# Attention and mixture-of-experts block on one core: smaller zero fills, fewer transfers for the row maxima, a shorter lead

## Chip, cores, metric

The kernel runs on one core of one Trainium2 chip. The metric is the device time of one launch in microseconds, as the median of several runs. A core has five engines with queues of their own: TensorE (PE; weight loads are shown as PEld), VectorE (DVE), ScalarE (ACT), GpSimd (POOL) and SyncE (SP), which here only issues DMA transfers.

## What is computed

The reference, cut to what matters:

```python
mod = (silu(c) @ wmod).reshape(4, 6, 1, -1)          # 4 batches, 6 rows of 128
sa, ca, ga, sb, cb, gb = ...                         # ga, gb kept at |g| >= 0.25
h = layernorm(x) * (1 + ca) + sa                     # x: (4, 512, 128)
x = x + ga * attention(h, Wq, Wk, Wv, Wo)
h = layernorm(x) * (1 + cb) + sb
x = x + gb * ffn(h, router_w, router_b, W, V, W_out)

# attention: 16 heads of 8
cov = (q - mean q) @ (k - mean k).T / 8
scores = cov + var(q)[:, None] * var(k)[None, :] / 8
out = softmax(scores) @ v;  return out @ Wo

# ffn: 8 experts, each token goes to its two best; hidden width 256
logits = h @ router_w.T + router_b
p = softmax(top-2 logits)
y[token] += p * ((h @ W[e]) * silu(h @ V[e])) @ W_out[e]
```

## The kernel before

Queries and keys are stacked in DRAM as bf16 parts that add up to float32 accuracy (`q_stack`, `k_stack`), 54 rows for a head, and are loaded from there into `q_op` and `k_op`. The attention works in 16 units: batch b = 0..3, group g = 0..3 of four heads; unit u = 4b + g. A unit has four steps t, one for a block of 128 tokens. All five engines run their own program, in order, and wait on semaphores.

In a step, TensorE makes the scores twice. `queries(n)` (L1340) gives scores with queries on the partitions for two heads and one block; VectorE reduces them to negative row maxima (`row_max`, L884, 128 of them). `keys` (L1355) gives the transposed scores, with the negative maximum added by two more rows of the operand, so that ScalarE can take exp straight away (L732, 256 of them). `values` (L1369) multiplies by v, and the row sums come from a column of ones.

The maxima have to be ready a unit ahead. TensorE transposes a unit's 16 columns of maxima (`maxima`, L1377) at the end of step t = 1 of the unit before; ScalarE rounds them to bf16 (`split_high`, L718), VectorE takes the rest (`split_low`, L890), and SyncE writes both parts into `q_op` with four transfers (`load_max`, L379: two halves of the partitions, two parts). The first key product of a unit waits for them. `LEAD` is the number of `queries` issued before the first key product; step s of the loop then issues `queries(2s + LEAD)` and the next one, and VectorE stands one maximum behind.

SyncE's order in a unit is: `load_max` of the next unit; in batch 0, unit 1, the zero fills; the stores of the stacks of a later batch; then, when all key products of the unit are made, the loads of the same group for the next batch (L370). The zero fills set the rows of unused expert slots (`slot_rows`, L408, two transfers) and of the two choices of each token (`choice_rows`, L411, two transfers). GpSimd waits for all four before it copies the values of batch 1 (L470).

The second half of a batch (output projection, residual, second layernorm, router, and the scatter of token rows into the experts' slots) is spread over the units of the next batch by hand. VectorE makes mean and variance, GpSimd the root and the shift (`roots`, L539 to L542), ScalarE normalises two of four token blocks (`scale_2`, L695) after the exps of step t = 3 of unit g = 1, VectorE the other two (L947), TensorE transposes them (`h2T`, L1403) at the end of step t = 0 of unit g = 2. GpSimd scatters the rows by 8 indirect transfers for a batch (L574). For the last batch this runs by itself after the attention, in two halves. `stay_warm` (L1295) issues transposes whose results nobody reads.

After the last scatter the slot rows are loaded in four pieces (L429), the experts run on them, GpSimd scatters the results to `choice_rows` (L603), and these are loaded, added and stored.

The unpacking of an operand's name in the rows: an output in a reused buffer has the name of the buffer, so that `sq` stands for the zeros and the result, `xn` for the empty rows, and `probs` for the loaded slot rows.

Of the kernel before, what the change touches and what calls it, by code (L numbers as in the profile page):

```python
# [24 lines left out]
ALU = mybir.AluOpType  # L25
# [3 lines left out]
P = 128  # L29
# [11 lines left out]
def adaln_moe_program(nc, x, wq, wk, wv, wo, router_w, router_b, w_up, v_gate, w_out, c, wmod, out):  # L41
# [28 lines left out]
    KS = MAX_ROW + 2  # L70
    LEAD = PT + 6
    PV_PIECES = 2
# [11 lines left out]
    with ExitStack() as ctx:  # L84
# [107 lines left out]
        sq_room = room(sq[:, :, :, :], "iws")  # L192
        FILL = 4 * S
        NCLEAR = 2 * N * E // (P * FILL)
# [28 lines left out]
        def key_bank(n):  # L223

            if n < LAST_Q:
# [7 lines left out]
        s_wqk = [sem(f"s_w{n}") for n in "qk"]  # L233
        s_clear = sem("s_clear")
        s_store = [sem(f"s_store{b}") for b in range(B)]
# [34 lines left out]
                             "h2_ok", "token_ok"))  # L270
        xn2_ok, xn2_act, shift2_ok = (sem(n) for n in ("xn2_ok", "xn2_act", "shift2_ok"))
        top_ok, topi_ok, chosen_ok, gap_ok, gexp_ok, den_ok, w1_ok, w2_ok, mask_ok, count_ok, carry_ok = (
# [55 lines left out]
        def _(sp):  # L328
# [44 lines left out]
            def load_max(b, g, i):  # L373

                sp.wait_ge(mpart_ok, b * G + (g + 1))
                for r in range(2):
                    for part in range(2):
                        row = r * HALF_ROWS + MAX_ROW + part
                        sp.dma_start(q_op[row:row + 1, g, :, :].rearrange("o h s -> o (h s)"),  # L379
                                     max_part[r * PT:(r + 1) * PT, i, part, :]).then_inc(s_mload[i], 16)  # L380

            for n in range(len(RUNS)):
                sp.wait_ge(part0_ok[0], n + 1)
                store_run(0, 0, n, False)
                sp.wait_ge(part0_ok[1], n + 1)
                store_run(0, 1, len(RUNS) - 1 - n, False)
# [10 lines left out]
            for b in range(B):  # L397
                for g in range(G):
                    if g < G - 1:
                        load_max(b, g + 1, (g + 1) % 2)  # L400
                    elif b < B - 1:
                        load_max(b + 1, 0, 0)
                    if (b, g) == (0, 1):

                        sp.wait_ge(empty_ok, 2)
                        er = slot_rows.rearrange("(a p k) r -> a p k r", a=NEMPTY, p=P)
                        for a in range(NEMPTY):
                            sp.dma_start(er[a], empty_rows[:, :, :]).then_inc(s_clear, 16)  # L408
                        zr = choice_rows.rearrange("(a p r) e -> a p (r e)", p=P, r=FILL // E)
                        for a in range(NCLEAR):  # L410
                            sp.dma_start(zr[a], zeros).then_inc(s_clear, 16)  # L411
                    if b < B - 1:
                        if g == 0:
                            sp.wait_ge(s_store[b + 1], 16 * 4 * len(RUNS))
                        elif g >= 2 and b + 2 < B:
                            store(b + 2, (g - 2,))
                        sp.wait_ge(key_mm, (b * G + (g + 1)) * (HU * TB))
                        load(b + 1, g)
                        if b == B - 2 and g > 0:

                            to, of = ((up_sb, w_up.rearrange("n e f -> e n f")), (gt_sb, v_gate.rearrange("n e f -> e n f")),
                                      (dn_sb, w_out.rearrange("n (f p) e -> p n f e", p=P)))[g - 1]
                            sp.dma_start(to, of).then_inc(s_ew, 16)
# [3 lines left out]
            for i in range(PIECES):  # L427
                chunks = slice(i * EP * CC, (i + 1) * EP * CC)
                sp.dma_start(xs[:, chunks, :], slot_rows.rearrange("(k p) r -> p k r", p=P)[:, chunks, :]  # L429
                             ).then_inc(s_xs[i], 16)  # L430
# [10 lines left out]
        def _(pool):  # L441
# [89 lines left out]
            def roots(job):  # L531

                b, n, t0, t1, _ = job
                ts = slice(t0, t1)
                pool.wait_ge(vareps2_ok, n + 1)
                if b > 0:
                    pool.wait_ge(xn2_ok, b)
                    pool.wait_ge(xn2_act, b)
                nc.gpsimd.tensor_scalar(minus_mean2[:, ts], mv2[:, ts, 0], -1.0, None, ALU.mult)  # L539
                nc.gpsimd.tensor_tensor(rstd2[:, ts], var_eps2[:, ts], root[:, ts], ALU.pow).then_inc(rstd2_ok, 1)  # L540
                pool.wait_ge(rstd2_ok, n + 1)
                nc.gpsimd.tensor_tensor(shift2[:, ts], minus_mean2[:, ts], rstd2[:, ts], ALU.mult).then_inc(shift2_ok, 1)  # L542
# [22 lines left out]
            def scatter(job):  # L565
                b, n, t0, t1, _ = job
                pool.wait_ge(h2_ok, n + 1)
                pool.wait_ge(token_ok, max(1, b))
                pool.wait_ge(w2_ok, n + 1)
                pool.wait_ge(dest_ok, n + 1)  # L570
                for k in range(2):
                    for t in range(t0, t1):
                        j = k * TB + t
                        nc.gpsimd.indirect_dma_start(  # L574
                            out=slot_rows, out_offset=bass.IndirectOffsetOnAxis(ap=dest[:, b % 2, j:j + 1], axis=0),
                            in_=routed[:, b % 2, t, :], in_offset=None,
                            bounds_check=SLOTS - 1, oob_is_err=False).then_inc(s_scat[b % 2], 16)

            pool.wait_ge(s_clear, 16 * (NEMPTY + NCLEAR))
            def next_values(b, groups):  # L580
# [5 lines left out]
            for b in range(1, B + 1):  # L586
# [6 lines left out]
                for step in (roots, rows, scatter):  # L593
                    if step is scatter and b + 1 < B:
                        next_values(b + 1, range(G - 2))
                    for job in jobs:
                        step(job)

            for e in range(NE):
                pool.wait_ge(slotw_ok, e // EP + 1)  # L600
# [8 lines left out]
        def _(act):  # L609
# [103 lines left out]
            def split_high(u):  # L713

                act.wait_ge(max_t, u + 1)
                if u >= 2:
                    act.wait_ge(s_mload[u % 2], 32 * (u - u % 2))
                nc.scalar.activation(max_part[:, u % 2, 0, :], misc[0:HU * TB, 0:P], ACT.Copy).then_inc(mpart_hi, 1)  # L718

            split_high(0)  # L720
            for b in range(B):
                for g in range(G):
                    u = b * G + g
                    for t in range(TB):
                        if t == 2 and u + 1 < UNITS:
                            split_high(u + 1)
                        for i, h in enumerate(KEY_ORDER):
                            n = (u * TB + t) * HU + i
                            act.wait_ge(key_mm, n + 1)
                            if u * TB + t >= 2:  # L730
                                act.wait_ge(pv_mm, u * TB + (t - 1))
                            nc.scalar.activation(probs[:, t % 2, h, :], ps[:, key_bank(n)[0], :], ACT.Exp).then_inc(exp_ok, 1)  # L732
                        if t == 0 and u > 0 and u % 2 == 0:
                            take_out(u // 2 - 1)
                        if b > 0 and (g, t) == (0, 3):
                            post_attnT(JOBS[b - 1])
                        if b > 0 and (g, t) == (1, 3):
                            scale_2(JOBS[b - 1])
                        if b > 0 and (g, t) == (2, 0):
# [484 lines left out]
        def _(pe):  # L1224
# [119 lines left out]
            def keys(u, g, t, i):  # L1344

                n, (r, h) = (u * TB + t) * HU + i, divmod(KEY_ORDER[i], HP)
                if t == 0 and i == 0:
                    pe.wait_ge(s_mload[u % 2], 64 * (u // 2 + 1))
                bank, back = key_bank(n)
# [226 lines left out]
```

## Time and profile before

| | us |
|---|---|
| median of 3 runs | 329.71 |
| lowest and highest | 328.25, 332.21 |
| time of the profiled execution | 327.73 |
| its span, from the first to the last instruction | 326.0 |
| granted TensorE clock over the span | 0.929 of 2.4 GHz |

The span falls into the projections (to about 27 us), the first maxima (to 44 us), the attention (to about 246 us), the tail of the last batch with its scatter (to 277 us), the experts (to 311 us), and the sum and the store. A row of the timeline gives the start and the duration, then the engine (a `q` behind it marks the engine's sequencer, which issues transfers), line, operation, output and inputs; in brackets stands the idle time of the engine just before, and what ended it. Times of one row are from one profiled execution.

### The profile page before, as it was taken

To read this page: it belongs to the slowest core of one execution; us is meant where nothing else is said; L and a number is where in the kernel's file an instruction comes from. 1 tells how busy PE (TensorE), PEld (TensorE's weight loads), DVE (VectorE), ACT (ScalarE), POOL (GpSimd) and SP (SyncE) were. 2 spreads that over 40 slices of the span, in tenths; PEclk is the share of its full clock that TensorE was granted. 3 is DMA by queue.
4 is the path that set the end of the run, shared out by engine and by line. 5 is a ranking of instruction groups with operands and counts; after the bars stand their busy time and mean duration, and the time that the engine had idled before them with its cause. 6 is when DMAs were issued, how large, how long until landed. Compare 5 with 4: busy or idle time off the path is not lost. (4 is left out here: it accounts for less than half of the span.)

```text
span 326.0 us, 6149 instructions
## 1 busy us (share of the span) xinstructions
PE 268.1 (82%) x2162; PEld 122.1 (37%) x2162; DVE 225.1 (69%) x489; ACT 184.6 (57%) x357; POOL 129.8 (40%) x167
## 2 busy tenths in 40 slices
PE   8888889997999899849989976998975977999200
PEld 7433332221333233212323321332323976899200
DVE  5987799996998989838898974898230470254136
ACT  2547449895787888537788844778872230232000
POOL 6208999941074230550031064004054366056700
PEclk9999999997999999958999996999997899999855
DMA  7355053296231105330123516000000000411174
GB/s 203 105 151 173 16 162 104 80 347 196 72 98 55 55 6 163 106 113 1 56 77 110 180 58 171 3 2 1 4 7 19 1 6 12 134 34 38 45 267 127
DMA packets 27398, 29.00 MB, mean 89 GB/s; under 512 B 5415, under 2 KB 21222, under 8 KB 27112
## 3 DMA queue, kind: packets, MB, share of 16 engines
q1 hardware_dynamic: 23528, 24.59, 24.6%
q0 software_dynamic: 1536, 2.05, 2.0%
q10 hardware_dynamic: 2304, 1.97, 1.8%
q8 instruction: 17, 0.28, 0.3%
q14 instruction: 13, 0.11, 0.1%
HBM read 15.12 MB, written 14.52 MB: 91 GB/s over the span
## 5 line engine op out<-in xcount | busy, mean ns | idle before, releaser
L884 DVE TENSOR_REDUCE neg_max<-ps 128x2 f32<-128x1024 f32 x128 | 152.0, 1219 | 25.3 <-PE ps L1340 13.1
L732 ACT ACTIVATE probs<-ps 128x512 f32<-128x512 f32 x256 | 139.2, 595 | 47.8 <-PE ps L1355 33.7
L1355 PE MATMUL ps<-q_op,k_op 56*128 56x512 bf16 x256 | 88.4, 397 | 15.9 <-issue 7.5
L1369 PE MATMUL ps<-probs,v_op 128*32 128x256 f32 x1024 | 85.7, 409 | 3.9 <-issue 2.7
L1340 PE MATMUL ps<-k_op,q_op 54*128 54x512 bf16 x256 | 72.6, 394 | 1.8 <-DVE neg_max L884 0.7
L574 POOL DMA_INDIRECT slot_rows<-routed,dest x32 | 31.8, 993 | 55.3 <-DVE dest L1048 46.8
L1355 PEld LDWEIGHTS ps<-q_op,k_op 56*128 56x128 bf16 x256 | 20.6, 93 | 80.6 <-ACT probs L732 52.2
L1369 PEld LDWEIGHTS ps<-probs,v_op 128*32 128x32 f32 x1024 | 20.9, 110 | 44.1 <-issue 42.1
L1295 PE MATMUL ps<-ident 128*128 128x128 f32 x219 | 31.3, 298 | 4.2 <-POOL ident L444 1.6
L1295 PEld LDWEIGHTS ps<-ident 128*128 128x128 f32 x219 | 27.4, 155 | 7.0 <-issue 3.5
L539 POOL TENSOR_SCALAR minus_mean<-mv 128x4 f32<-128x4 f32 (+1 forms) x5 | 1.2, 242 | 58.6 <-DVE var_eps L937 58.4
L603 POOL DMA_INDIRECT choice_rows<-qk_rest,back x16 | 15.6, 973 | 18.3 <-DVE slot_w L1188 11.4
L1340 PEld LDWEIGHTS ps<-k_op,q_op 54*128 54x128 bf16 x256 | 13.6, 94 | 11.0 <-DVE neg_max L884 5.1
L1543 PE MATMUL ps<-hT,qk_part 128*128 128x256 f32 x64 | 15.3, 383 | 0.3 <-ACT hT L757 0.3
L470 POOL COPY v_op<-v_raw 128x64 f32<-128x64 f32 x32 | 6.3, 236 | 23.3 <-PE ps L1369 19.4
L1198 DVE TENSOR_TENSOR xn<-ps,xn 128x512 f32<-128x512 f32 x8 | 5.5, 692 | 11.1 <-PE ps L1543 10.1
L761 ACT ACTIVATE xn<-ps 128x512 f32<-128x512 f32 x8 | 4.8, 597 | 14.4 <-PE ps L1543 8.8
L1543 PEld LDWEIGHTS ps<-hT,qk_part 128*128 128x128 f32 x64 | 11.5, 190 | 1.8 <-ACT hT L757 0.5
L898 DVE RECIPROCAL den_rec<-ps 128x32 f32<-128x32 f32 x8 | 2.8, 352 | 13.1 <-PE ps L1382 12.5
L452 POOL TENSOR_TENSOR rstd<-var_eps,root 128x4 f32<-128x4 f32 x4 | 4.1, 1024 | 16.6 <-DVE var_eps L781 16.6
L757 ACT ACTIVATE hT<-ps 128x256 f32<-128x256 f32 x8 | 3.0, 379 | 12.9 <-PE ps L1530 12.9
L1553 PE MATMUL ps<-qk_part,xn 128*128 128x128 f32 x64 | 8.5, 276 | 0.9 <-DVE xn L1198 0.9
(167 smaller groups left out, 289.3 us busy)
## 6 DMA issues: line engine op xcount, KB each, us to landing
q_op<-q_stack SPq DMA_DIRECT2D x32, 108.0 KB
k_op<-k_stack SPq DMA_DIRECT2D x32, 108.0 KB
choice_rows<-sq SPq DMA_DIRECT2D x2, 1024.0 KB, 7.0
q_stack<-qk_part SPq DMA_DIRECT2D x4, 384.0 KB, 2.7
k_stack<-qk_part SPq DMA_DIRECT2D x4, 384.0 KB, 2.7
slot_rows<-xn SPq DMA_DIRECT2D x2, 528.0 KB, 3.4
probs<-slot_rows SPq DMA_DIRECT2D x4, 264.0 KB, 3.8
x_sb<-in_L_attn_x SPq DMA_DIRECT2D x4, 256.0 KB, 4.3
```

Of the source, the lines that this page charges most:

```text
L470: last = nc.gpsimd.tensor_copy(v_op[:, g, :, r * HP:(r + 1) * HP, c0:c0 + D], v_raw[:, b, :, heads].rearrange("p t (h d) -> p t h d", d=D))
L574: nc.gpsimd.indirect_dma_start(out=slot_rows, out_offset=bass.IndirectOffsetOnAxis(ap=dest[:, b % 2, j:j + 1], axis=0), in_=routed[:, b % ...
L603: nc.gpsimd.indirect_dma_start(out=choice_rows, out_offset=bass.IndirectOffsetOnAxis(ap=back[:, k:k + 1], axis=0), in_=y_sb[:, k, :], in_o ...
L732: nc.scalar.activation(probs[:, t % 2, h, :], ps[:, key_bank(n)[0], :], ACT.Exp).then_inc(exp_ok, 1)
L884: nc.vector.tensor_reduce(out=neg_max[:, n // PT % 2, n % PT:QT:PT], in_=ps[:, bank:bank + 2, :], axis=AX.X, op=ALU.max, negate=True).then ...
L1198: nc.vector.tensor_tensor(hid[:, e % 2, :, :], ps[:, 2 + e % 2, :].rearrange("p (f s) -> p f s", s=CAP), gate[:, e % 2, :].rearrange("p (f ...
L1295: nc.tensor.transpose(ps[:, bank, 0:P], ident[:, :], ident[:, :])
L1340: last = mm(ps[:, bank + r, :], q_op[rows, u % G, h, t * P:(t + 1) * P], k_op[rows, u % G, h, :], start=True, stop=True)
L1355: mm(ps[:, bank, :], k_op[rows, g, h, t * P:(t + 1) * P], q_op[rows, g, h, :], start=True, stop=True).then_inc(key_mm, 1)
L1369: last = mm(ps[32 * h:32 * h + 32, PV_BANK, cols], v_op[:, g, t, h, :], probs[:, t % 2, h, cols], start=(t == 0 and u % 2 == 0 and piece = ...
L1543: last = mm(ps[:, bank + e % 2, f * CAP:(f + 1) * CAP], w[:, e, f * P:(f + 1) * P], xT[:, e % 2, :], start=True, stop=True)
L1553: last = mm(ps[:, 6 + d % 2, k * E:(k + 1) * E], hid[:, d % 2, f, k * P:(k + 1) * P], dn_sb[:, d, f, :], start=(f == 0), stop=(f == FC - 1))
```

## The change

- `LEAD` goes from 14 to 13 (`PT` is 8).
- The zeros buffer has half the size, so `choice_rows` is cleared by four transfers of half the size. The two fills of `slot_rows` go out after the loads of units 1 and 2, the four of `choice_rows` after the loads of units 4 to 7. GpSimd waits for the former ahead of its first scatter of token rows, and for the latter ahead of the scatter of the experts' results.
- `load_max` issues two transfers for a unit, one for each part, over both halves of the partitions. The first waits only for ScalarE's part.
- GpSimd's `roots` makes the root ahead of the negated mean, with one more wait on the latter.
- ScalarE's `scale_2` goes from the end of step t = 3 of unit g = 1 to step t = 0 of unit g = 2, behind the second of the four exps.
- A partition of the loaded slot rows holds two neighbouring rows of an expert, 1056 bytes in one piece, where it held two rows 128 apart.

```diff
-    LEAD = PT + 6
+    LEAD = PT + 5
...
-        FILL = 4 * S
+        FILL = 2 * S
...
             def load_max(b, g, i):
-                sp.wait_ge(mpart_ok, b * G + (g + 1))
-                for r in range(2):
-                    for part in range(2):
-                        row = r * HALF_ROWS + MAX_ROW + part
-                        sp.dma_start(q_op[row:row + 1, g, :, :].rearrange("o h s -> o (h s)"),
-                                     max_part[r * PT:(r + 1) * PT, i, part, :]).then_inc(s_mload[i], 16)
+                for part, done in enumerate((mpart_hi, mpart_ok)):
+                    sp.wait_ge(done, b * G + (g + 1))
+                    row = MAX_ROW + part
+                    sp.dma_start(q_op[row:row + HALF_ROWS + 1:HALF_ROWS, g, :, :].rearrange("o h s -> o (h s)"),
+                                 max_part[:, i, part, :]).then_inc(s_mload[i], 16)
...
-                    if (b, g) == (0, 1):
-                        sp.wait_ge(empty_ok, 2)
-                        er = slot_rows.rearrange("(a p k) r -> a p k r", a=NEMPTY, p=P)
-                        for a in range(NEMPTY):
-                            sp.dma_start(er[a], empty_rows[:, :, :]).then_inc(s_clear, 16)
-                        zr = choice_rows.rearrange("(a p r) e -> a p (r e)", p=P, r=FILL // E)
-                        for a in range(NCLEAR):
-                            sp.dma_start(zr[a], zeros).then_inc(s_clear, 16)
...
                         load(b + 1, g)
+                        if b == 0 and g in (1, 2):
+                            sp.wait_ge(empty_ok, 2)
+                            sp.dma_start(empty_v[g - 1], empty_rows[:, :, :]).then_inc(s_clear, 16)
+                        elif b == 1:
+                            sp.dma_start(zero_v[g], zeros).then_inc(s_zero, 16)
...
-                sp.dma_start(xs[:, chunks, :], slot_rows.rearrange("(k p) r -> p k r", p=P)[:, chunks, :]
+                sp.dma_start(xs[:, chunks, :].rearrange("p (e c) r -> p e c r", c=CC),
+                             slot_rows.rearrange("(e p c) r -> p e c r", p=P, c=CC)[:, i * EP:(i + 1) * EP, :, :]
                              ).then_inc(s_xs[i], 16)
...
-                nc.gpsimd.tensor_scalar(minus_mean2[:, ts], mv2[:, ts, 0], -1.0, None, ALU.mult)
                 nc.gpsimd.tensor_tensor(rstd2[:, ts], var_eps2[:, ts], root[:, ts], ALU.pow).then_inc(rstd2_ok, 1)
+                nc.gpsimd.tensor_scalar(minus_mean2[:, ts], mv2[:, ts, 0], -1.0, None, ALU.mult).then_inc(mean2_ok, 1)
+                pool.wait_ge(mean2_ok, n + 1)
...
+                if b == 0:
+                    pool.wait_ge(s_clear, 16 * NEMPTY)
...
-            pool.wait_ge(s_clear, 16 * (NEMPTY + NCLEAR))
...
+            pool.wait_ge(s_zero, 16 * NCLEAR)
             for e in range(NE):
...
                             nc.scalar.activation(probs[:, t % 2, h, :], ps[:, key_bank(n)[0], :], ACT.Exp).then_inc(exp_ok, 1)
+                            if b > 0 and (g, t, i) == (2, 0, 1):
+                                scale_2(JOBS[b - 1])
...
-                        if b > 0 and (g, t) == (1, 3):
-                            scale_2(JOBS[b - 1])
```

## Rows read from the trace of the kernel before

**Rows 1.** Span and clock; page part 5: busy us, mean ns, idle before.

```profile
core 0: 326.0 us, clock 0.929
...
L884 DVE TENSOR_REDUCE neg_max<-ps 128x2 f32<-128x1024 f32 x128 | 152.0, 1219 | 25.3 <-PE ps L1340 13.1
...
L732 ACT ACTIVATE probs<-ps 128x512 f32<-128x512 f32 x256 | 139.2, 595 | 47.8 <-PE ps L1355 33.7
```

**Rows 2.** Stage windows: length, busy PE PEld DVE ACT POOL, clock, DMA, GB/s.

```profile
64.45:74.70 10.25, 9.98 (x101) 3.00 (x97) 9.74 (x10) 9.45 (x19) 5.40 (x9) 1.00 0.89 329
...
74.70:76.70 2.00, 0.03 (x4) 0.00 (x0) 0.52 (x1) 0.13 (x1) 0.00 (x0) 1.00 0.93 255
...
76.70:83.00 6.30, 6.27 (x49) 1.37 (x49) 4.31 (x4) 4.22 (x8) 0.41 (x2) 0.73 0.41 136
...
132.90:145.00 12.10, 7.39 (x56) 1.91 (x52) 6.04 (x9) 3.94 (x8) 8.50 (x11) 0.78 0.47 148
...
239.00:251.80 12.80, 7.59 (x70) 3.44 (x69) 0.85 (x3) 5.07 (x10) 8.15 (x9) 0.87 0.05 15
```

**Rows 3.** Timeline around the first unit's start: start us, us.

```profile
40.05 10.33 DVE L884 TENSOR_REDUCE neg_max<-ps 128x2 f32<-128x1024 f32 x9
...
40.15 2.75 SPq L379 DMA_DIRECT2D q_op<-max_part  x4
...
43.03 0.39 PE L1340 MATMUL ps<-k_op,q_op 54*128 54x512 bf16 x2
...
44.43 0.38 PE L1355 MATMUL ps<-q_op,k_op 56*128 56x512 bf16 x1
...
49.33 0.28 PE L1377 MATMUL ps<-ident,neg_max 128*16 128x128 f32 x1
```

**Rows 4.** Timeline, units 0 to 3: sync queue, and TensorE's wait.

```profile
54.35 0.32 SPq L370 DMA_DIRECT2D k_op<-k_stack  x1
...
62.96 1.18 SPq L408 DMA_DIRECT2D slot_rows<-xn  x2
...
65.97 1.26 SPq L370 DMA_DIRECT2D q_op<-q_stack  x1
...
70.99 2.67 SPq L379 DMA_DIRECT2D q_op<-max_part  x4
...
76.73 0.39 PE L1355 MATMUL ps<-q_op,k_op 56*128 56x512 bf16 x1 [1.99 <-DMA q_op<-max_part]
```

**Rows 5.** Page part 6: KB each, median us from issue to landing.

```profile
choice_rows<-sq SPq DMA_DIRECT2D x2, 1024.0 KB, 7.0
slot_rows<-xn SPq DMA_DIRECT2D x2, 528.0 KB, 3.4
```

**Rows 6.** Timeline around the normalisation in unit 6.

```profile
111.22 0.39 PE L1355 MATMUL ps<-q_op,k_op 56*128 56x512 bf16 x1
...
112.20 0.88 ACT L695 ACTIVATE xn<-x_sb,shift,rstd 128x128 f32<-128x128 f32 x2 [0.84 <-POOL shift L542]
...
112.98 2.14 ACT L732 ACTIVATE probs<-ps 128x512 f32<-128x512 f32 x4
...
116.21 1.23 DVE L884 TENSOR_REDUCE neg_max<-ps 128x2 f32<-128x1024 f32 x1 [0.64 <-PE ps L1340]
```

**Rows 7.** Waits, whole run: us in total, times, longest.

```profile
DVE neg_max L884 <- remote: 11.5, 4, 3.1
...
ACT xn L695 <- POOL shift L542: 6.4, 4, 3.9
```

**Rows 8.** Tail: timeline, final chain, DMA rates of 277:280 and 310:316.

```profile
257.24 0.23 POOL L539 TENSOR_SCALAR minus_mean<-mv 128x2 f32<-128x2 f32 x1 [7.83 <-DVE var_eps L937]
...
276.84 2.95 DMA probs<-slot_rows
...
GB/s 0 0 0 0 0 0 0 0 0 0 0 14 84 99 120 162 120 141 141 127 232 289 331 331 345 324 317 317 338 338 338 338 338 338 338 338 345 310 303 289
...
GB/s 382 55 0 0 0 0 0 0 0 0 0 109 27 232 164 109 164 96 96 300 410 410 396 382 396 355 423 423 423 396 410 410 369 410 410 437 396 410 396 396
```

More of the change, by code:

```diff
@@ L233, in adaln_moe_program @@
         s_wqk = [sem(f"s_w{n}") for n in "qk"]
-        s_clear = sem("s_clear")
+        s_clear, s_zero = sem("s_clear"), sem("s_zero")
         s_store = [sem(f"s_store{b}") for b in range(B)]
@@ L270, in adaln_moe_program @@
                              "h2_ok", "token_ok"))
-        xn2_ok, xn2_act, shift2_ok = (sem(n) for n in ("xn2_ok", "xn2_act", "shift2_ok"))
+        xn2_ok, xn2_act, shift2_ok, mean2_ok = (sem(n) for n in ("xn2_ok", "xn2_act", "shift2_ok", "mean2_ok"))
         top_ok, topi_ok, chosen_ok, gap_ok, gexp_ok, den_ok, w1_ok, w2_ok, mask_ok, count_ok, carry_ok = (
@@ L373, in load_max @@
             def load_max(b, g, i):
-                sp.wait_ge(mpart_ok, b * G + (g + 1))
-                for r in range(2):
-                    for part in range(2):
-                        row = r * HALF_ROWS + MAX_ROW + part
-                        sp.dma_start(q_op[row:row + 1, g, :, :].rearrange("o h s -> o (h s)"),
-                                     max_part[r * PT:(r + 1) * PT, i, part, :]).then_inc(s_mload[i], 16)
+                for part, done in enumerate((mpart_hi, mpart_ok)):
[3 more added lines that the diff above has]
+                                 max_part[:, i, part, :]).then_inc(s_mload[i], 16)
+            assert NEMPTY == 2 and NCLEAR == G
+            empty_v = slot_rows.rearrange("(a p k) r -> a p k r", a=NEMPTY, p=P)
+            zero_v = choice_rows.rearrange("(a p r) e -> a p (r e)", p=P, r=FILL // E)
             for n in range(len(RUNS)):
@@ L716, in split_high @@
                 if u >= 2:
-                    act.wait_ge(s_mload[u % 2], 32 * (u - u % 2))
+                    act.wait_ge(s_mload[u % 2], 16 * (u - u % 2))
                 nc.scalar.activation(max_part[:, u % 2, 0, :], misc[0:HU * TB, 0:P], ACT.Copy).then_inc(mpart_hi, 1)
@@ L1347, in keys @@
                 if t == 0 and i == 0:
-                    pe.wait_ge(s_mload[u % 2], 64 * (u // 2 + 1))
+                    pe.wait_ge(s_mload[u % 2], 32 * (u // 2 + 1))
                 bank, back = key_bank(n)
```

## The prediction

> **What bounds the kernel now.** I read the per-engine groups first. One row maximum on VectorE takes 1219 ns and there are 128 of them; one exp on ScalarE takes 595 ns and there are 256 [rows 1]. A step of the attention loop has two maxima (2.44 us) and four exps (2.38), so VectorE sets the pace where nothing else interferes, with ScalarE close behind. The idle column says the rest: VectorE stands idle 25.3 us before its maxima, ScalarE 47.8 us before its exps [rows 1]. The stage windows show where that time lies. From 64.45 to 74.70 us VectorE is busy 9.74 of 10.25 us, 95%, at a granted clock of 1.00; from 74.70 to 76.70 us nearly nothing runs; in the 6.30 us after that the clock is 0.73 and VectorE is busy 4.31 us [rows 2]. Holes of another kind lie in the stretches at 132.90 and 239.00 us, in which GpSimd scatters token rows [rows 2].
>
> So the change has to be read at four places: the start of the first unit (the lead), the hole at 74.70 us (zero fills and maxima), ScalarE's wait before its normalisation, and the tail.
>
> **The lead, 14 to 13.** Before the first key product TensorE issues 14 score products for the maxima, each gated by VectorE two maxima earlier. VectorE runs nine maxima back to back in 10.33 us, 1.15 us each; product 12 starts at 43.03 us and the first key product, behind product 13, at 44.43 us [rows 3]. With a lead of 13, keys follow product 12. They also need the first unit's maxima landed: the four issues end at 40.15 + 2.75 = 42.90 us and the key starts at 44.43, so landing takes at most 1.53 us after the last issue [rows 3]. Two issues instead of four end at about 40.15 + 1.38 = 41.5, and landing by 43.1 does not hold the key back. Saved: the pace of one maximum, **1.2 us** (0.6, if the landing holds the key, to 1.2). VectorE's own chain gets no shorter, but after its last maximum half a step less of exps is left, so the same is saved whichever engine paces a stretch. What it costs: the transpose of a unit's maxima stands in TensorE's order at the end of a unit's second step, with keys and queries queued behind it. Now it finds its last maximum finished: the seventh of the nine in a row ends at 40.05 + 7 x 1.148 = 48.09 us and the transpose starts at 49.33, 1.24 us later [rows 3]. One maximum less of lead uses up nearly all of that in a unit that VectorE paces; units slowed by the router's work have more. I count **+0.2 us** (0 to 1).
>
> **Zero fills in portions, and two transfers for the maxima.** At 62.96 us the sync queue issues two fills of 528 KB, then two of 1024 KB, 3.1 MB in one piece, and only then the next unit's loads, the first of which takes 1.26 us to issue where 0.32 is usual [rows 4, 5]. The maxima of the fourth unit (number 3) are issued behind them at 70.99 us, four issues of 0.67 us ending at 73.66, and TensorE, which needs them, resumes at 76.73: 3.07 us after the last issue, against at most 1.53 for the first unit [rows 3, 4]. It waits 1.99 us for exactly this transfer [rows 4]. With the change one 528 KB portion goes out after the loads of units 1 and 2 and one of 512 KB after those of units 4 to 7. In unit 1 the portion leaves at about 66 us and lands by 70 (3.4 us [rows 5]), before the maxima's first transfer; and the second transfer ends its issue about 1.3 us after VectorE has finished, not 2.7. So the wait goes. Its price includes what came after: from 74.70 to 83.00 us VectorE, at its 95%, would have done 7.9 us of work and did 0.52 + 4.31 = 4.8 [rows 2]. That is **3.1 us** (2.0 for the wait alone, to 3.3).
>
> The row shows a pause of 2.00 us followed by a granted clock of 0.73, a mix of 2.4 and 1.2 GHz, where the clock before was 1.00 [rows 2]. The Trainium skill, page "TensorE: Matmul & The Clock Gate", section "What's actually happening", says that the throttled clock is the default and that activity releases it. By that rule the slow stretch leaves together with the pause, and the term is the whole 3.1 rather than 2.0; the trace agrees as far as it goes, with 0.73 against 1.00.
>
> What is late next? The portions stand in the sync queue ahead of the following unit's maxima. These come about 5 us after a unit's start (49.33 against 44.43 [rows 3]); the loads go out at the start in about 4 x 0.33 us [rows 4] and a portion lands 3.4 us from issue [rows 5]: down at about 5 us, just as the maxima come, with some 1.3 us of further spare from the shorter issue. The portion after unit 7 leaves at about 140 us, inside the first scatter stretch, where TensorE is already starved (7.39 us busy in 12.10 [rows 2]); VectorE waits 11.5 us in four waits for an event that the profile calls remote [rows 7]. More traffic there costs between 0 and 3.4 us, the landing time of a portion [rows 5]. The scatter stretch at 239.00 moves hardly anything else (15 GB/s) and has its hole as well (7.59 us busy in 12.80) [rows 2], so ordinary traffic isn't what makes these holes: I take **+0.3**. GpSimd's half memset, and its wait for the fills that is gone, give nothing: nobody stood waiting for its copies. The shorter issue of the maxima elsewhere hides behind exps; near the end, where row maxima no longer pace, I count **-0.3 us** (0 to -0.6).
>
> The Trainium skill, page "DMA: Bandwidth & Descriptors", section "Bandwidth", speaks against cutting transfers: it asks for 1 MiB or more in each for three quarters of the peak. By that rule the portions would land late for their size, which is what the slower rival below needs. The trace does not agree: 528 KB in 3.4 us and 1024 KB in 7.0 are the same rate [rows 5].
>
> **ScalarE's normalisation behind two exps.** In unit 6 ScalarE waits 0.84 us for GpSimd's shift, normalises two tiles in 0.88 us, and only then starts four exps at 112.98 [rows 6]. Over three batches and the tail these waits sum to 6.4 us; the longest, 3.9, is in the tail and stays, so 2.5 are in the loop [rows 7]. With two exps first, the exps begin when their key product is there, 111.22 + 0.39 us, and two of them end near 112.7 [rows 6], after the shift, so the wait is covered. ScalarE then has the same work to do but starts it about 0.55 us earlier; VectorE, which idles 0.64 us until 116.21 for a score product queued behind the transposes that need this normalisation, gets most of it [rows 6]. I take 0.5 us for each of three batches, **1.5 us** (0.3 lost, if the transposes come to wait in TensorE's order, to 2.5).
>
> **GpSimd's root first, and slot rows.** In the tail 0.23 us of negated mean stand ahead of the root [rows 8]; exchanged, VectorE gets the root 0.2 us earlier, but ScalarE needs the shift, which needs both, and the transposes wait for both engines: 0 (0.1 lost to 0.2). The first slot rows take 2.95 us on the final chain; once they flow, in 528-byte pieces, the queue moves about 338 GB/s, where the 2048-byte pieces of the choice rows reach about 410 [rows 8]. For 264 KB this is 0.80 against at best 0.66 us: **0.1 us** (0 to 0.2).
>
> **Sum.** -1.2 + 0.2 - 3.1 + 0.3 - 0.3 - 1.5 - 0.1 = -5.7 us. Against the profiled execution, 327.7 us (326.0 of span [rows 1] and 1.7 around it), that is 322.0. The median of the runs shown, 329.7, lies 2.0 above the profiled one, so the forecast for a median is 329.7 - 5.7 = **324.0 us**, 1.7% faster. About 1% is what a measurement of this kernel can tell from no change.
>
> **Rivals.**
> The shorter lead gives back. If VectorE runs later than in the unit read above, TensorE waits for the last maximum of every unit; 0.3 us in each of 15 units is 4.5 us, 4.3 more than counted: 328.3. For it: that unit has nothing left. Against: VectorE's idle time elsewhere [rows 1].
> The last portion lengthens the first scatter stretch by its own 3.4 us [rows 5]: 324.0 + 3.1 = 327.1. For it: that stretch carries 148 GB/s already; against: the stretch at 239.00 [rows 2].
> Slower: portions collide with the maxima. Where a portion is still in the queue when the following maxima are issued, that unit repeats the wait of unit 3 with its slow clock, 3.1 us. Two collisions eat the gain (6.2 against 5.7); four of six give 324.0 + 12.4 = 336.4. It decides once portions land more than 1.3 us later than the 3.4 us above. For it: the slow issue of the load behind the fills [rows 4]; against: 3.1 MB stood there, not 0.5.
> More: every term at its far end, -7.9 us, 321.8.
>
> **How the numbers follow.** Forecast 0.58 (its own range 322 to 326.2), more 0.07, lead gives back 0.17, scatter stretch 0.10, collisions 0.08. Faster by over 1% (below 326.4) is 0.65, within 1% 0.27, slower 0.08. The range runs from the far end of the terms, less 1.0 for the scatter of the runs (their lowest is 1.5 below their median), 320.8, to the lead's rival, 328.6 with 0.3 of it.
>
> **What would show it.** Right: no long wait of TensorE on the maxima's transfer at unit 3 and a clock of 1.00 there; first key near 43.2 us; ScalarE's wait for the shift gone in the loop; fills in six places without a pause behind them. Wrong: new waits of TensorE on the last maximum at the transpose, a longer first scatter stretch, or waits on the maxima's transfer in units 3 to 8.

## Result and profile after

The median fell from 330.19 to 325.04 us (10 runs of each on one chip); the ratio is 0.981, 95% interval [0.976, 0.987]. Taken again on another chip the changed kernel stood at 0.979 [0.970, 0.988]. The forecast was 324.0, or 0.983. Executions of one kernel fall into a fast and a slow state: every ratio here is of fast runs alone (the medians of all runs would make 0.984), while the profiles of e2, e5, e7, e8 and e10 below are of slow executions.

The first fence is the core's span and the two groups that pace the loop, in the changed kernel (line numbers have moved by two from here on).

```profile
core 0: 317.9 us, clock 0.941
...
L886 DVE TENSOR_REDUCE neg_max<-ps 128x2 f32<-128x1024 f32 x128 | 151.6, 1218 | 21.4 <-PE ps L1342 11.9
...
L734 ACT ACTIVATE probs<-ps 128x512 f32<-128x512 f32 x256 | 139.4, 597 | 43.4 <-PE ps L1357 29.4
```

The mean of one instruction is the same; VectorE stands idle 3.9 us less and ScalarE 4.4 less than in [rows 1]. The stage windows say where (columns as in [rows 2]): the first three lie around units 2 and 3, the last two are scatter stretches.

```profile
62.77:73.00 10.23, 9.96 (x101) 3.00 (x98) 9.73 (x10) 9.42 (x20) 5.98 (x9) 1.00 0.47 148
73.00:75.00 2.00, 2.00 (x24) 0.50 (x16) 1.91 (x2) 1.72 (x5) 0.00 (x0) 1.00 0.63 202
75.00:81.30 6.30, 6.30 (x62) 2.04 (x62) 6.14 (x7) 5.63 (x11) 0.41 (x2) 1.00 0.50 172
...
128.54:140.64 12.10, 6.61 (x51) 1.50 (x51) 6.18 (x8) 4.49 (x9) 8.23 (x12) 0.84 0.58 190
232.29:245.09 12.80, 7.58 (x68) 3.44 (x69) 0.85 (x3) 5.03 (x10) 8.12 (x9) 0.87 0.05 15
```

The hole of unit 3 is gone: where VectorE did 0.52 us in 2.00 and 4.31 in 6.30 [rows 2], it does 1.91 and 6.14, at a granted clock of 1.00 throughout. The scatter stretches are what they were. Next the timeline of the first unit's start and of the transpose of its successor's maxima.

```profile
39.40 1.17 SPq L378 DMA_DIRECT2D q_op<-max_part  x2
...
42.88 0.39 PE L1342 MATMUL ps<-k_op,q_op 54*128 54x512 bf16 x2
...
43.10 0.38 PE L1357 MATMUL ps<-q_op,k_op 56*128 56x512 bf16 x1
...
45.58 3.48 DVE L886 TENSOR_REDUCE neg_max<-ps 128x2 f32<-128x1024 f32 x3
...
48.07 0.27 PE L1379 MATMUL ps<-ident,neg_max 128*16 128x128 f32 x1
```

Keys now follow product 12 (42.88) instead of product 13, and the transpose at 48.07 comes right behind the unit's last maximum, the second of the three in a row (45.58 + 2 x 1.16 = 47.90); before, 1.24 us lay between [rows 3]. The same views for the sync queue, for TensorE at unit 3, and for ScalarE and VectorE at unit 6:

```profile
64.13 0.35 SPq L414 DMA_DIRECT2D slot_rows<-xn  x1
...
68.90 1.05 SPq L378 DMA_DIRECT2D q_op<-max_part  x2
...
73.41 0.39 PE L1357 MATMUL ps<-q_op,k_op 56*128 56x512 bf16 x1
...
76.23 0.35 SPq L414 DMA_DIRECT2D slot_rows<-xn  x1
...
78.92 1.08 SPq L378 DMA_DIRECT2D q_op<-max_part  x2
...
107.12 1.32 ACT L734 ACTIVATE probs<-ps 128x512 f32<-128x512 f32 x2 [0.29 <-PE ps L1357]
...
108.34 0.87 ACT L697 ACTIVATE xn<-x_sb,shift,rstd 128x128 f32<-128x128 f32 x2
...
112.51 1.23 DVE L886 TENSOR_REDUCE neg_max<-ps 128x2 f32<-128x1024 f32 x1 [0.33 <-PE ps L1342]
```

The key of unit 3 at 73.41 shows no wait where [rows 4] has 1.99 us. ScalarE's 0.84 us before the normalisation [rows 6] is gone. The view of waits over the whole run, which answers to [rows 7], and the page's transfers, which answer to [rows 5]:

```profile
ACT probs L734 <- remote: 10.8, 4, 3.6
DVE neg_max L886 <- remote: 6.1, 2, 3.1
...
ACT xn L697 <- POOL shift L542: 3.4, 1, 3.4
...
PE ps L1379 <- DVE neg_max L886: 1.8, 3, 0.9
```

```profile
slot_rows<-xn SPq DMA_DIRECT2D x2, 528.0 KB, 4.7
probs<-slot_rows SPq DMA_DIRECT2D x4, 264.0 KB, 3.5
```

Of the waits for the shift only the tail's is left, and TensorE waits for the last maximum at three transposes, 1.8 us in all, where the kernel before has one such wait of 0.9.

Below I compare lengths, not absolute times, since profiles differ by up to 7 us in where the first unit starts (42.30 to 49.46 us). A unit's length runs from its first key product to that of the next unit; "start" is from the first unit's transpose to its first key product, "root" in the tail from the last oT copy to GpSimd's root. All are read from the timelines, in us. The labels e1 to e12 are those of the experiments.

```
kernel          start  u0+1   u2+3   u6     u7+8   u10    u11+12 u13+14 root
before           5.48  20.03  24.07  13.26  31.42  13.28  30.54  23.25  6.9
changed          4.30  20.08  20.82  12.65  30.98  12.65  30.61  22.62  5.5
changed (e7)     4.30  20.08  20.82  12.65  32.06  12.65  31.21  22.62  7.7
e1 lump          4.31  20.08  20.81  12.66  32.06  12.66  31.26  22.62  7.7
e2 lead 14       5.47  20.03  20.82  12.65  30.98  12.65  31.83  22.68  7.0
e3 old place     4.30  20.08  20.81  13.28  32.07  13.30  31.16  23.25  7.5
e4 four maxima   5.17  19.74  20.86  12.65  31.70  12.65  31.18  22.62  7.7
e5 lump + four   5.18  19.75  25.28  12.65  32.68  12.65  30.72  22.62  7.5
e6 lead 12       3.17  21.90  22.31  13.28  32.98  13.28  34.13  24.67  6.7
e8 spread        4.31  20.08  20.81  12.66  23.36  12.66  23.35  22.63  7.7
e9 small old     4.30  20.09  20.82  12.65  31.63  12.65  31.16  22.61  7.9
e10 before+spr.  5.48  20.03  25.14  13.26  23.35  13.56  23.67  24.88  7.3
e11 pairs        4.31  20.09  20.82  12.65  24.14  12.41  24.55  23.23  7.7
e12 spr.+warm    4.31  20.08  20.82  12.65  23.35  12.65  23.35  22.62  6.4
```

From before to changed: start -1.18, u0+1 +0.05, u2+3 -3.25, u6, u10 and u13+14 -0.61, -0.63 and -0.63, in sum -6.25 us. The measured ratio makes 0.0186 x 330.19 = 6.1. The span fell by more, 8.1 us; the profiled execution of the changed kernel had a fast tail (root 5.5) that none of its repeats and variants shows, so I don't count that to the change. The interval of the repeat, e7, holds both of the ratios that its expectation sets against each other; its tail, 7.7, speaks for the smaller gain.

### The profile page after: what moved, and what is told of

The parts are those of the page before. It is cut to its first block, busy times and chain, and to the rows that moved or that the text cites. A ratio compares the mean times of both kernels' runs of the same rounds, so it can differ in the third digit from the quotient of the medians.

```text
span 317.9 us, 6115 instructions
## 1 busy us (share of the span) xinstructions
PE 262.3 (83%) x2158; PEld 121.0 (38%) x2158; DVE 224.3 (71%) x489; ACT 184.0 (58%) x357; POOL 128.7 (40%) x167
## 4 chain that ended last, share of the span: by engine, by line
PE 41%; DVE 23%; issue 11%; ACT 7%; DMA 5%; another core or an unknown queue 5%; POOL 5%; SPq 1%; POOLq 1%; ACTq 0%; DVEq 0%
PE ps L1371 13%; PE ps L1357 11%; DVE neg_max L886 11%; PE ps L1342 6%; ACT probs L734 5%; POOL choice_rows L605 4%; PE ps L1297 2%; PE ps L1384 1%; POOL slot_rows L576 1%; PE ps L1398 1%; DMA qk<-choice_rows 1%; PE ps L1545 1%; DMA k_op<-k_stack 1%; PE ps L1411 1%
## 5 line engine op out<-in xcount | busy, mean ns | idle before, releaser
L1357 PE MATMUL ps<-q_op,k_op 56*128 56x512 bf16 x256 | 87.0, 392 | 13.2 <-ACT probs L734 8.5
L1371 PE MATMUL ps<-probs,v_op 128*32 128x256 f32 x1024 | 84.1, 402 | 4.5 <-issue 2.7
L1342 PE MATMUL ps<-k_op,q_op 54*128 54x512 bf16 x256 | 71.8, 390 | 1.2 <-DMA k_op<-k_stack 0.4
L1297 PE MATMUL ps<-ident 128*128 128x128 f32 x215 | 30.0, 294 | 4.1 <-POOL ident L443 1.6
L1297 PEld LDWEIGHTS ps<-ident 128*128 128x128 f32 x215 | 26.4, 152 | 6.5 <-issue 3.5
L538 POOL TENSOR_TENSOR rstd<-var_eps,root 128x4 f32<-128x4 f32 (+1 forms) x5 | 4.6, 927 | 57.0 <-DVE var_eps L939 56.9
```

The lines of the kernel that those rows point to most:

```text
L1297: nc.tensor.transpose(ps[:, bank, 0:P], ident[:, :], ident[:, :])
L1342: last = mm(ps[:, bank + r, :], q_op[rows, u % G, h, t * P:(t + 1) * P], k_op[rows, u % G, h, :], start=True, stop=True)
L1357: mm(ps[:, bank, :], k_op[rows, g, h, t * P:(t + 1) * P], q_op[rows, g, h, :], start=True, stop=True).then_inc(key_mm, 1)
L1371: last = mm(ps[32 * h:32 * h + 32, PV_BANK, cols], v_op[:, g, t, h, :], probs[:, t % 2, h, cols], start=(t == 0 and u % 2 == 0 and piece = ...
```

## Experiments

**What removed unit 3's wait: e1, e4, e5, e7.** Each undoes part of the change in the changed kernel. e1 puts the fills back in one lump:

```diff
+                    if (b, g) == (0, 1):
+                        sp.wait_ge(empty_ok, 2)
+                        for a in range(NEMPTY):
+                            sp.dma_start(empty_v[a], empty_rows[:, :, :]).then_inc(s_clear, 16)
+                        for a in range(NCLEAR):
+                            sp.dma_start(zero_v[a], zeros).then_inc(s_zero, 16)
                     if b < B - 1:
...
                         load(b + 1, g)
-                        if b == 0 and g in (1, 2):
-                            sp.wait_ge(empty_ok, 2)
-                            sp.dma_start(empty_v[g - 1], empty_rows[:, :, :]).then_inc(s_clear, 16)
-                        elif b == 1:
-                            sp.dma_start(zero_v[g], zeros).then_inc(s_zero, 16)
```

> The changed kernel with all six fills (2 x 528 KB, 4 x 512 KB) issued at one point again, in unit 1 ahead of the loads, as in the kernel before; the other parts stay changed. Forecast's theory (the portions remove the wait at unit 3, worth 3.1 us): units 2 and 3 are together 3.1 us longer than in the changed kernel, TensorE waits about 2 us for the maxima's transfer there and the granted clock falls below 1.00 behind it; ratio to the kernel before about 0.991. Rival (the two shorter maxima transfers remove most of it, by leaving the queue 1.3 us earlier): the wait is under 0.8 us, no slow clock, units 2 and 3 at most 0.8 us longer; ratio about 0.984.

e4 takes the maxima in four transfers again, all of which wait for both parts:

```diff
-                for part, done in enumerate((mpart_hi, mpart_ok)):
-                    sp.wait_ge(done, b * G + (g + 1))
-                    row = MAX_ROW + part
-                    sp.dma_start(q_op[row:row + HALF_ROWS + 1:HALF_ROWS, g, :, :].rearrange("o h s -> o (h s)"),
-                                 max_part[:, i, part, :]).then_inc(s_mload[i], 16)
+                sp.wait_ge(mpart_ok, b * G + (g + 1))
+                for r in range(2):
+                    for part in range(2):
+                        row = r * HALF_ROWS + MAX_ROW + part
+                        sp.dma_start(q_op[row:row + 1, g, :, :].rearrange("o h s -> o (h s)"),
+                                     max_part[r * PT:(r + 1) * PT, i, part, :]).then_inc(s_mload[i], 16)
...
```

> The changed kernel with a unit's maxima in four transfers of one row, issued once both halves are there, as in the kernel before; lead 13 and the fills in portions stay. Forecast's theory (the two transfers are needed for the start, where the shorter lead gives the maxima 1.2 us less time, and hide elsewhere): the first key product comes 0.4 to 0.9 us later than in the changed kernel, no unit from 2 to 9 is more than 0.1 us longer, ratio 0.983 to 0.984. Rival (the portions only go through without a wait because the maxima leave the queue sooner): TensorE waits on the maxima's transfer in units 2 to 8, at least 1 us in two of them; ratio 0.988 or more.

e5 does both:

> The changed kernel with both parts undone: six fills in one place in unit 1 and the maxima in four transfers; lead 13 and the new place of the normalisation stay. Theory A (either part alone is enough: what made unit 3 late was the fills leaving the queue 2 to 3 us later because four issues stood ahead of them, and the next maxima behind them taking four issues more): the wait of about 2 us at unit 3 is back, units 2 and 3 together are 3 us longer than in the changed kernel (20.8 becomes about 24), granted clock below 1.00 there; ratio to the kernel before about 0.990. Theory B (the fills are not what made that transfer late; some other thing of the old order did): units 2 and 3 keep 20.8 us; ratio 0.982 to 0.985.

e7 is the changed kernel, unedited:

> The changed kernel once more, beside the others on this chip. The terms as the profiles show them (lead 1.1, unit 3's wait 3.25, normalisation 1.9): ratio 0.981. If instead the profiled execution's whole difference were real (8.1 us, of which 1.3 in the tail's clock): 0.975. The loop's units outside the scatter stretches should repeat to 0.05 us; units 8 and 12 and the tail may move by 1 to 3 us.

Measured: e1 0.980 [0.977, 0.984], e4 0.987 [0.983, 0.991], e5 0.999 [0.994, 1.004], e7 0.979 [0.970, 0.988]. With the lump alone, units 2 and 3 are as short as with portions (20.81); with four transfers alone too (20.86); with both they take 25.28. So e1 fell out by the rival, and my theory of the portions failed as a theory of the cause: either part removes the wait by itself, as theory A of e5 had it. The timeline of e1, sync queue and TensorE:

```profile
59.94 0.88 SPq L408 DMA_DIRECT2D slot_rows<-xn  x2
60.86 5.06 SPq L410 DMA_DIRECT2D choice_rows<-sq  x4
...
69.04 1.06 SPq L378 DMA_DIRECT2D q_op<-max_part  x2
...
73.55 0.39 PE L1358 MATMUL ps<-q_op,k_op 56*128 56x512 bf16 x1
```

The same rows of e5, and its stage window behind the wait:

```profile
66.28 2.16 SPq L409 DMA_DIRECT2D slot_rows<-xn  x2
68.48 3.76 SPq L411 DMA_DIRECT2D choice_rows<-sq  x4
...
75.54 2.68 SPq L379 DMA_DIRECT2D q_op<-max_part  x4
...
80.29 0.60 PE L1359 MATMUL ps<-q_op,k_op 56*128 56x512 bf16 x1 [2.24 <-DMA q_op<-max_part]
```

```profile
80.40:91.00 10.60, 10.60 (x81) 2.51 (x79) 7.65 (x8) 6.69 (x13) 0.41 (x2) 0.72 0.31 91
```

In e1 the two issues end at 69.04 + 1.06 = 70.10 and the key starts at 73.55 without a wait for them: 3.45 us to land, more than the 3.07 that the slow landing of before took. In e5 the four issues end at 75.54 + 2.68 = 78.22, after the key is due (80.29 - 2.24 = 78.05). The four issues cost twice, since those of unit 2 also hold back the fills behind them: the first fill goes out 16.7 us after the first key in e1 (59.94 against 43.26) and 18.3 in e5 (66.28 against 48.02). What the wait costs with its clock is 25.28 - 20.82 = 4.5 us in e5, 3.25 in the profile of before. (e5's ratio lies 2.0% above e7's, some 6.5 us; 4.5 here and 0.5 at the start are located.) The Trainium skill, page "Perfetto Trace Analysis", section "DMA Optimizations", says that splitting transfers may allow some to start sooner. What agrees with it here is e4: with the fills in portions, which are also spread over the units, even four issues of maxima cause no wait at unit 3 (20.86). Once the maxima need two issues, the portions are worth nothing (20.82 against 20.81 in e1).

e4 also shows what the two transfers are for: the start. Sync queue and TensorE:

```profile
40.29 2.76 SPq L379 DMA_DIRECT2D q_op<-max_part  x4
...
44.26 0.37 PE L1358 MATMUL ps<-q_op,k_op 56*128 56x512 bf16 x1 [0.70 <-DMA q_op<-max_part]
```

The first key comes 0.87 us later after its transpose, of which units 0 and 1 give back 0.34. Without the two transfers the shorter lead would have gained 0.6 us instead of 1.13 (start and units 0 and 1 together: 25.51 before, 24.91 in e4, 24.38 changed). The start came out by e4's theory, and its rival's waits of 1 us and more in units 2 to 8 do not appear (weight loads wait 0.5 us at most); but the ratio, 0.987, lies some 2 us above the changed kernel's 0.981, of which these 0.5 us are all that is located.

**The lead: e2 and e6.**

```diff
-    LEAD = PT + 5
+    LEAD = PT + 6
```

In e6 it is PT + 4.

> The changed kernel with the lead of 14 score products again. Forecast's theory (the lead is worth 1.2 us at the start and costs 0.2 at transposes): the first key product comes 1.2 us later, all units keep their lengths within 0.1 us, ratio to the kernel before about 0.985. Rival (the shorter lead takes something from units slowed by the router's work or by scatters): the first key product comes 1.2 us later, but units 6 to 15 together are 0.5 to 4 us shorter; ratio 0.970 to 0.981.

> The changed kernel with a lead of 12 score products. Theory A (the margin of the transpose over its last maximum, 0.15 us in units 1, 8 and 12, is used up, so a shorter lead gives back): the first key product comes 1.2 us earlier, units that VectorE paces (0 to 2, 8, 12) are 0.3 to 1.1 us longer each, in sum 2 to 6 us; ratio to the kernel before 0.985 to 0.995, slower than the changed kernel. Theory B (the wait at the transpose is absorbed by the queued key and query products, which run ahead of VectorE): units grow by under 0.1 us; ratio about 0.977.

Measured: e2 0.986 [0.981, 0.992], e6 1.025 [1.018, 1.033]. One product more costs 1.17 us at the start and gives 0.05 back in units 0 and 1; from unit 2 on, outside the scatter stretches, no unit changes by more than 0.1 us, as the forecast's theory had it. One product less gains 1.13 us at the start and then loses in nearly every unit: the loop from the first key to the last exp grows from 195.98 to 210.05 us. The view of waits of e6 says where:

```profile
PE ps L1379 <- DVE neg_max L886: 14.8, 16, 2.3
```

All 16 transposes wait for their last maximum, 14.8 us against 1.8 in the changed kernel. From the end of that maximum to the transpose, the timelines give 1.2 to 3.4 us after the first unit with a lead of 14, 0.14 to 1.5 with 13, and 0.15 in every unit with 12. Lead 13 is the last before the edge, and e6's theory A was right in kind and too mild in size.

**The normalisation: e3.**

```diff
-                            if b > 0 and (g, t, i) == (2, 0, 1):
-                                scale_2(JOBS[b - 1])
+                        if b > 0 and (g, t) == (1, 3):
+                            scale_2(JOBS[b - 1])
```

> The changed kernel with ScalarE's normalisation ahead of the unit's exps again. Forecast's theory (0.5 us for each of three batches): units 6, 10 and 14 are 0.5 us longer each, VectorE's wait of about 0.64 us in that step is back, the rest is unchanged; +1.5 us, ratio to the kernel before about 0.986. Rival (the next step takes back what the first step gains): units 6, 10 and 14 are within 0.1 us of the changed kernel's; ratio 0.981.

Measured 0.991 [0.987, 0.995]. The timeline of unit 6 in e3, ScalarE and VectorE, and its wait over the run:

```profile
107.81 0.88 ACT L697 ACTIVATE xn<-x_sb,shift,rstd 128x128 f32<-128x128 f32 x2 [0.87 <-POOL shift L542]
...
108.59 2.13 ACT L734 ACTIVATE probs<-ps 128x512 f32<-128x512 f32 x4
...
111.82 1.23 DVE L886 TENSOR_REDUCE neg_max<-ps 128x2 f32<-128x1024 f32 x1 [0.66 <-PE ps L1342]
```

```profile
ACT xn L697 <- POOL shift L542: 6.4, 4, 3.8
```

Units 6, 10 and 14 are longer by 0.63, 0.65 and 0.64 us (unit 14 is 11.95 against 11.31), 1.9 in sum. Within the unit, the first step gives 1.05 us and the second takes 0.42 back (4.38 and 3.01 against 3.33 and 3.43), so both theories saw a part. The ratio lies 1.0% above the changed kernel's, some 3 us, of which these 1.9 are located.

**Slot rows and root order: e9.**

```diff
-                sp.dma_start(xs[:, chunks, :].rearrange("p (e c) r -> p e c r", c=CC),
-                             slot_rows.rearrange("(e p c) r -> p e c r", p=P, c=CC)[:, i * EP:(i + 1) * EP, :, :]
+                sp.dma_start(xs[:, chunks, :], slot_rows.rearrange("(k p) r -> p k r", p=P)[:, chunks, :]
...
+                nc.gpsimd.tensor_scalar(minus_mean2[:, ts], mv2[:, ts, 0], -1.0, None, ALU.mult)
                 nc.gpsimd.tensor_tensor(rstd2[:, ts], var_eps2[:, ts], root[:, ts], ALU.pow).then_inc(rstd2_ok, 1)
-                nc.gpsimd.tensor_scalar(minus_mean2[:, ts], mv2[:, ts, 0], -1.0, None, ALU.mult).then_inc(mean2_ok, 1)
-                pool.wait_ge(mean2_ok, n + 1)
```

> The changed kernel with the old layout of the slot rows' transfer (528-byte pieces) and with the negated mean ahead of the root again; one profile. Forecast's terms: slot rows 0.1 us slower, root order 0. From the profiles so far (before 17.29 us from the last h2T copy to the first slot load, all changed kernels 17.0; median landing 3.8 and 3.5 us): the stretch from h2T to the first slot load is 17.3 again if the order of the roots is what shortened it, 17.0 if not; the median landing of the slot rows is 3.8 if the pieces matter, 3.5 if not.

One profile: 17.04 us to the first slot load, counted, like the 17.29 and 17.0, from the first of the tail's two h2T copies and not the last, so the order of the roots isn't what made 17.29 into 17.0. The slot rows' median landing is 3.7 us, and over the changed layout's profiles it goes from 3.5 to 3.8. Both edits are below what these runs can tell.

**The scatter stretches: e8, e11, e10, e12.** One of my rivals placed a cost there, and these stretches are the largest loss left in [rows 2]. In the changed kernel GpSimd issues eight indirect transfers with 0.30 us between them:

```profile
127.88 1.25 POOL L576 DMA_INDIRECT slot_rows<-routed,dest  x1 [15.22 <-issue]
129.42 0.97 POOL L576 DMA_INDIRECT slot_rows<-routed,dest  x1 [0.30 <-issue]
```

e8 lets each wait for the start of another step:

```diff
                         j = k * TB + t
+                        if b + 2 < B:
+                            pool.wait_ge(key_mm, (((b + 2) * G * TB) + j) * HU + 1)
+                            if j == TB:
+                                next_values(b + 2, range(G - 2, G))
...
-                if b > 1 and b < B:
-                    next_values(b, range(G - 2, G))
```

> The changed kernel with the eight scatters of batches 0 and 1 spread over the steps of the following two units, one at the start of each step, instead of back to back; GpSimd's value copies for that batch's last two groups stand between the fourth and the fifth. Theory A (late semaphore updates come from scatters back to back, from some 3 us after the first): the first steps of units 8 and 12 fall from about 8 us to below 5, units 7 to 9 and 11 to 13 together are 3 to 7 us shorter for each batch; ratio 0.945 to 0.965. Theory B (each scatter costs the loop its time wherever it stands, about 1 us for each): units 8 and 9 share the same loss, sum within 1 us; ratio 0.978 to 0.984.

e11 waits at every second scatter (j - j % 2 in place of j), so that two stand together:

> The changed kernel with the scatters of batches 0 and 1 in pairs: two back to back at the start of every second step. Theory A (updates come late only from about 3 us after the first of a row of scatters): two take about 2.5 us, so nothing is late; units 8 and 12 stay at 11.8 us, ratio 0.935. Theory B (any two back to back already make updates late by about 2.5 us): each pair costs some 2 us, units 8 and 9 together 4 to 8 us longer than with single scatters; ratio 0.96 to 0.98.

e10 puts e8's edit into the kernel before:

> The kernel before, with the scatters of batches 0 and 1 spread over the steps of two units as in the spread version, and none of the change. Theory A (the change's gain has nothing to do with the scatter stretches): spread alone gains some 15 us, ratio 0.951 to 0.958, 1.5 to 2.2% slower than changed plus spread (0.935). Theory B (part of what the change gains or loses hangs on the stretches, so that the two don't add): ratio 0.940 or less, or 0.965 or more.

e12 is e8 with more warming work (transposes whose results nobody reads) in the tail; beside e8's edit it has

```diff
-            stay_warm(5, SPARE_BANK)
+            stay_warm(24, SPARE_BANK)
```

> The spread version with 24 instead of 5 warming transposes between the last values and the output transposes of the tail, where TensorE now stands idle 3.9 us and the next matmuls run at half clock. Theory A (the pause there is what leaves the tail slow; in the changed kernel's first profile the clock happened to hold): from the last oT copy to the root 5.5 us instead of 7.6, ratio 0.928 to 0.931. Theory B (the clock is down already before the last values, and the warming work does not raise it in time, or delays the outputs): 7.4 us or more, ratio 0.935 to 0.940.

Measured: e8 0.935 [0.927, 0.942], e11 0.951 [0.944, 0.957], e10 0.959 [0.949, 0.968], e12 0.928 [0.923, 0.933], a median of 306.42 us, the best of all versions run. GpSimd's timeline in e8, and its stage windows over the two former stretches:

```profile
136.48 1.25 POOL L580 DMA_INDIRECT slot_rows<-routed,dest  x1 [19.65 <-PE ps L1359]
138.97 0.97 POOL L580 DMA_INDIRECT slot_rows<-routed,dest  x1 [1.25 <-PE ps L1359]
```

```profile
135.00:148.20 13.20, 12.88 (x123) 4.13 (x120) 12.59 (x15) 10.95 (x22) 4.92 (x8) 1.00 0.39 130
182.30:195.50 13.20, 12.88 (x123) 4.12 (x120) 12.60 (x15) 10.95 (x22) 4.77 (x8) 1.00 0.43 126
```

The same scatters, with waits between, cost nothing that can be seen: VectorE is busy 12.59 of 13.20 us at a clock of 1.00, where it was 6.18 of 12.10 at 0.84, and no exp or maximum of these units waits for a remote event. (e8 also moves the value copies of two groups between the fourth and the fifth scatter. The changed kernel's waits show no matmul that waits for such a copy, and e11 moves them likewise, so I put the gain down to the waits; the copies alone were not tried.) Units 7 to 8 and 11 to 12 take 23.4 us each instead of 31 to 32. Theory A held, and the gain was larger than it said. Pairs fell between their theories: units 8 and 9 are 0.8 and 0.9 us longer than in e8, the loop 2.9 (183.62 against 180.71), so already two in a row cost something; the ratio's 1.6% would be 5 us, and the rest isn't located. The change is worth about as much without the stretches: 0.935 against 0.959, 2.5%, with intervals that take in 1.9% (e10's rests on two runs, and its ratio lies at the upper edge of its theory A); without the change, e10 takes 4.3 us more in units 2 and 3 and 2.3 in units 13 and 14.

For the tail I read the stage windows around the attention output: before, e8, e12 (two stretches).

```profile
251.20:256.20 5.00, 4.95 (x30) 4.98 (x31) 1.41 (x7) 0.77 (x2) 0.00 (x0) 0.66 0.02 3
```

```profile
233.90:239.80 5.90, 5.84 (x28) 5.87 (x29) 1.40 (x6) 0.77 (x2) 0.00 (x0) 0.51 0.01 3
```

```profile
226.80:231.30 4.50, 4.50 (x28) 4.48 (x25) 0.00 (x0) 0.60 (x1) 1.27 (x3) 0.57 0.06 16
231.30:235.00 3.70, 3.70 (x34) 3.36 (x32) 1.42 (x7) 0.66 (x2) 0.00 (x0) 1.00 0.00 0
```

After its pause TensorE goes through this work at 0.51 in e8, nearly all at the lower level, 1.2 GHz. With 24 transposes in the pause it is at 1.00 when the output comes, at the price of about 1 us in which the transposes themselves, still at 0.57, stand in its way; the root comes 6.4 us after oT instead of 7.7 (e8, and e11 as well), between its two theories. The intervals of e8 and e12 overlap, so the gain of 1.2 us is a row, not a measured time.

## Why the prediction came out

- **Lead, -1.2 + 0.2.** Right at the start (-1.18) and too careful at the transposes (+0.05). One of the signs of being wrong shows in small, the two more waits at transposes. The reason was right: 1.24 us of margin were used up to 0.15. The rival "the shorter lead gives back" is real, and stands one product further on (e6).
- **Portions and two transfers, -3.1.** The size was right (-3.25); the reason failed in the step that let both together remove the wait. Either is enough (e1, e4). I had counted 1.3 us for the shorter issue and left the rest to the portions, but the key needs only that the issue ends in time, and an earlier issue of unit 2's maxima lets the fills start earlier as well.
- **The slow clock behind the wait** left with it: 0.73 became 1.00, and e5 brought 0.72 back together with a pause of 2.24 us. The Trainium skill, page "TensorE: Matmul & The Clock Gate", section "What's actually happening", says that the throttled clock is the default and that activity releases it; the trace agrees.
- **Last portion, +0.3.** No sign of it. The stretch of units 7 and 8 took 30.98 and 32.06 us with the portion, 32.06 without (e1); with 1.1 us between two runs of one kernel, 0.3 could not be seen. Ordinary traffic isn't what makes these holes, as I argued from the stretch at 239.00 us: in e8 the first scatter stretch carries 130 GB/s and has none.
- **Shorter issue near the end, -0.3.** It gave nothing: units 13 and 14 take 22.62 us with four transfers too (e4). The 0.63 us that they lost belong to the normalisation (e3: 23.25).
- **Normalisation, -1.5.** Mis-sized: 0.5 for each batch was 0.64, in sum -1.9.
- **Slot rows -0.1, root order 0.** Not to be told from nothing.
- **Collisions of portions with maxima**, the slower rival: it was to decide once portions land more than 1.3 us later than 3.4. The 528 KB portions did take 4.7 us, right at that bound, and still no unit of the changed kernel waits for its maxima's transfer. It did not happen, and by less room than I had counted.

The terms sum to -6.25 instead of -5.7: -0.13 at the lead, -0.15 at unit 3, -0.3 at the portion, +0.3 at the shorter issue, -0.37 at the normalisation, +0.1 at the slot rows. Two of these misses cancel, so the forecast's nearness to 325.04 is in part luck. (The far ends of its terms add up to -8.0, not -7.9; nothing hangs on it.)

## What to carry to other kernels

Where two edits aim at one wait, undo each alone and then both: a wait that ends last by 2 us can be removed twice over, and the profile after can't say by which. A look-ahead that has no margin left in some of the units is at its edge: read the distance between the last producer and its consumer in every unit before cutting it, since the first step gained 1.1 us here and the next one lost some 13 by the profiles (15 by the ratio). And where one engine issues indirect transfers back to back and the others starve, try waits between them before anything else.

## What the runs showed of the hardware

With eight scatters of 0.97 us, 0.30 us apart, VectorE and ScalarE wait up to 3.1 and 3.6 us in the changed kernel's loop for events that the profile calls remote. With little other traffic it is no better: in the tail's stretch, at 15 GB/s, ScalarE waits 1.8 and 4.7 us for such events. The same eight, one at each step of about 2.5 to 3 us, cause no such wait in the loop, and the two stretches give back some 8 us each. Why the events come late is open; the runs show that spacing the scatters removes the waits.

Issuing a transfer on the sync queue right behind large ones was slow: in e1 four fills of 512 KB took 5.06 us to issue behind two of 528 KB, where such a portion by itself takes 0.35 in the changed kernel:

```profile
95.79 0.35 SPq L416 DMA_DIRECT2D choice_rows<-sq  x1
```

The loads behind the fills felt it too (1.26 against 0.32 us [rows 4]); the four small transfers of the maxima did not (2.67 us behind the fills, 2.75 at the start [rows 3, 4]).
